# Expert blocks of a top-2 mixture: first weights as the stationary operand in plain fp32 instead of three split products

## The chip, the cores and the metric

One core of a Trainium2 chip runs one program. The metric is the device time of one execution in microseconds (us). Engines are called PE (TensorE), PEld (its weight loads), DVE (VectorE), ACT (ScalarE), POOL (GpSimd) and SP (the engine whose queue issues most DMAs).

## The reference

x has 2 batches of 1024 tokens with 128 channels. Four layers are added to it in turn, each fed with its own layer norm:

```
x = x + attn_a(layernorm(x))     # causal, 16 heads of 8, ALiBi, over all 1024 tokens
x = x + ffn(layernorm(x))
x = x + attn_b(layernorm(x))     # 8 heads of 16 in shifted windows of 64, its output doubled
x = x + ffn(layernorm(x))
```

ffn is a mixture of 8 experts of which each token takes 2:

```
scores = x @ Wr.T + br;  idx = top_k(scores + biases_N, 2);  val = softmax(scores)[idx], normalised to sum 1
h = x @ Wl1[n] + bl1[n]                    # 128 -> 512; a = h[:256], b = h[256:]
y = (silu(a) * b) @ Wl2[n] + bl2[n]        # 256 -> 128
out = sum of val * y over the two experts of the token
```

## The kernel before

**Order of the whole.** Attention A is worked off in 8 units (2 batches x 4 groups of heads) by the list `ORDER`, in which every engine finds its own part. `BESIDE_A` puts work of the first mixture layer beside units 5 to 7: norms, router, `ROUTE` (the two picks), `RANK` and `SLOTS` (where each token's row goes), and the scatter of batch 0 (`SCATTER_SOME`). Then comes `moe(0)`, then attention B by `B_PLAN`, then `moe(1)`.

**Mixture.** A dispatch d is one batch in one layer (d = 0, 1 in `moe(0)`, 2, 3 in `moe(1)`). Its 2048 token copies are sorted by expert into 23 blocks of 128 rows in HBM. POOL scatters them with 16 indirect DMAs (L998), SP loads the blocks back (L895), the blocks go through their expert, SP stores each block of results (L900), POOL gathers them with 16 indirect DMAs (L1008), and DVE adds them with their weights (`COMBINE`, L1449).

**Steps.** `moe_plan` (L185) is a list of steps for the 46 blocks of a layer with other work beside them: `FINISH` (the end of attention A), norms and router of the second batch at steps 2 to 5, `ROUTE` at 5 to 9, `EXP` at 7, `RANK` at 10, `SLOTS` at 11 to 14, `SCATTER` at 12, `WEIGH` at 15 and 16, the load of the second batch at 21, the gathers of the first at 26, its `COMBINE` at 34 and 40. Each engine goes through this list in order. DVE takes 4 small operations at each `ROUTE`, `SLOTS` or `WEIGH`. The scatter of the second batch waits for the 8th operation of `SLOTS` (L686).

**One block** (`block_step`, L1955), 2 or 3 steps from end to end: PE turns the rows (`turn_rows`, L1943). ACT copies them rounded to fp32r (`high_rows`, L1253) and DVE takes the rest (`low_rows`, L1542). The rows are the stationary operand. PE adds in one bank of 512 columns the bias (a bf16 product of 3 rows of ones with the bias in three bf16 parts, L1966), high rows times low weights (L1974), high times high (L1978) and low times high (L1987). ACT takes silu of 256 columns (L1259), DVE multiplies (`gate`, L1549), PE turns the two halves of the product (L1946), ACT copies them (`hidden_copy`, L1265), PE multiplies by the second weights in plain fp32 (`down`, L1952, two matmuls) and adds the second bias (L1990), and ACT copies the result (`y_copy`, L1272). PE picks the expert's weights by a slice whose start is in a register (`of_expert`, L1931).

**What the splits need.** In units 5 and 6 ACT rounds eight pieces of the first weights (L1222) and POOL subtracts (L1062); `w_piece_at` (L792) places them. At slot 8 of unit 7 POOL splits the biases into three parts (`split_biases`, L974 to L983). SP stores them as rows (L880), behind a wait in its loop over the row maxima:

```
if n == 2 * (GROUPS + 3) + 1:
    sp.wait_ge(s_bias_cut, 1)
    for k in range(PARTS):
        sp.dma_start(bias_rows[k:k + 1], biases_cut[:, k, :]).then_inc(s_bias, 16)
sp.wait_ge(s_ring2_read, RING2["MAX", u, half] + 1)
```

After this wait SP issues the DMAs of the second half's maxima of unit 7 (L883), for which PE's score products (L1751) wait (L1746). POOL also masks the diagonal tiles of attention A (L971), in its own order behind the scatters.

## Time and profile before

| what | value |
|---|---|
| median of 3 runs | 713.45 us (710.99 to 720.55) |
| the profiled execution's own time | 714.16 us |
| its span in the profile | 712.4 us |
| PE busy | 552.3 us (78%) |
| DVE busy | 393.8 us (55%) |
| ACT busy | 363.6 us (51%) |
| POOL busy | 231.5 us (33%) |

The profile is of one execution. A busy PE is not PE at its peak: matmuls overlap, and the starts of two rows say more than the length of one. PE's clock is granted at one of two levels, 2.4 or 1.2 GHz; a granted clock of 1.00 is the first, 0.50 the second. Times in rows are us from the span's start, and means are in ns.

### The profile page before, as it was taken

The page shows a single profiled execution, that of the slowest core. Times are in us where ns is not written, and L with a number is a line of the kernel's source. Part 1 is how long each engine was busy: PE and PEld are TensorE (multiplying, and loading weights), DVE is VectorE, ACT ScalarE, POOL GpSimd, SP SyncE. Part 2 cuts the span into 40 slices and gives each one's busy share as a digit, 9 for nine tenths or more (in the row PEclk, how much of TensorE's full clock was granted, in tenths as well). Part 3 has the DMA queues.
Part 4 walks back from the last instruction along what each step waited for, and adds up shares of the span by engine and source line. Part 5 has one row for each costly group of instructions (what it writes and reads, how often), then busy time and mean ns, then how long its engine had stood idle before and what let it go on. Part 6 is the DMA issues. An engine that isn't in the chain of part 4 may idle for free.

```text
span 712.4 us, 12330 instructions
## 1 busy us (share of the span) xinstructions
PE 552.3 (78%) x3928; PEld 298.5 (42%) x3928; DVE 393.8 (55%) x919; ACT 363.6 (51%) x874; POOL 231.5 (33%) x317
## 2 busy tenths in 40 slices
PE   1788888888979872879987999866964599699920
PEld 1243323323333320147655666423443266466620
DVE  3797888888886971044541256747764255224402
ACT  1557777777776752643642556633430265345510
POOL 1334213213182477012170530530007203526034
PEclk9998999999999997796995999978885599889975
DMA  6435661082120000300123220110001301323112
GB/s 132 128 105 90 172 171 55 2 136 102 49 60 2 4 34 29 85 4 13 31 82 100 64 54 27 42 27 1 2 1 45 100 21 50 116 64 84 56 41 66
DMA packets 59837, 43.54 MB, mean 61 GB/s; under 512 B 7820, under 2 KB 56364, under 8 KB 59764
## 3 DMA queue, kind: packets, MB, share of 16 engines
q1 hardware_dynamic: 55680, 34.36, 19.2%
q0 software_dynamic: 4096, 8.40, 4.1%
q8 instruction: 35, 0.57, 0.4%
q14 instruction: 26, 0.21, 0.1%
HBM read 21.93 MB, written 20.58 MB: 60 GB/s over the span
## 4 chain that ended last, share of the span: by engine, by line
PE 46%; issue 19%; POOL 14%; ACT 8%; DVE 7%; DMA 4%; SPq 2%; POOLq 0%; ACTq 0%; DVEq 0%
PE ps L1770 9%; POOL expert_rows L998 8%; PE ps L1751 6%; ACT probs L1146 6%; PE ps L1952 4%; POOL block_rows L1008 4%; PE ps L1946 3%; PE ps L1966 3%; PE ps L1716 3%; DVE tile_max L1386 3%; PE ps L1943 2%; PE ps L1974 2%; PE ps L1987 2%; PE ps L1978 2%; PE ps L1990 1%
## 5 line engine op out<-in xcount | busy, mean ns | idle before, releaser
L1146 ACT ACTIVATE probs<-ps 128x512 f32<-128x512 f32 (+1 forms) x320 | 155.3, 560 | 80.4 <-PE ps L1751 80.2
L1386 DVE TENSOR_REDUCE tile_max<-ps 128x2 f32<-128x1024 f32 (+1 forms) x144 | 171.7, 1221 | 33.5 <-PE ps L1730 25.4
L1751 PE MATMUL ps<-stacked_k_q 54*128 54x512 bf16 (+3 forms) x384 | 84.8, 343 | 32.7 <-ACT probs L1146 18.3
L1549 DVE TENSOR_TENSOR hidden<-ps,silu 128x256 f32<-128x256 f32 x92 | 39.0, 424 | 117.6 <-ACT silu L1259 117.4
L1008 POOL DMA_INDIRECT block_rows<-expert_results,slot x64 | 60.9, 951 | 104.4 <-DMA expert_results<-y_s 85.6
L998 POOL DMA_INDIRECT expert_rows<-x_normed,slot x64 | 63.0, 985 | 96.0 <-DVE slot L686 51.6
L1770 PE MATMUL ps<-probs,v_ones 128*9 128x512 f32 (+3 forms) x768 | 80.6, 509 | 8.2 <-ACT ctx_s L1154 5.0
L1952 PEld LDWEIGHTS ps<-w_s,hidden_t 128*128 128x128 f32 x368 | 73.3, 204 | 13.4 <-issue 4.9
L971 POOL TENSOR_SCALAR_AFFINE_SELECT probs<-probs 128x512 f32<-128x512 f32 x64 | 40.0, 638 | 118.3 <-ACT probs L1146 118.1
L1716 PE MATMUL ps<-stacked_k_q 51*128 51x512 bf16 (+3 forms) x384 | 68.8, 338 | 11.0 <-DVE tile_max L1386 7.6
L1952 PE MATMUL ps<-w_s,hidden_t 128*128 x368 | 74.5, 289 | 3.4 <-ACT y_s L1272 3.2
L1751 PEld LDWEIGHTS ps<-stacked_k_q 54*128 54x128 bf16 x384 | 23.3, 94 | 118.9 <-ACT probs L1146 86.0
L1265 ACT COPY hidden_t<-ps 128x256 f32<-128x256 f32 x92 | 34.4, 373 | 63.3 <-PE ps L1946 63.1
L1946 PE MATMUL ps<-ident_s,hidden 128*128 128x128 f32 x184 | 57.0, 314 | 0.2 <-ACT hidden_t L1265 0.2
L1943 PE MATMUL ps<-ident_s,block_rows 128*128 128x128 f32 x92 | 32.0, 348 | 29.5 <-DMA block_rows<-expert_rows 27.7
L1259 ACT ACTIVATE silu<-ps 128x256 f32<-128x256 f32 x92 | 35.4, 385 | 37.2 <-PE ps L1987 37.0
L1542 DVE TENSOR_TENSOR block_t_lo<-ps,block_t_hi 128x128 fp32r<-128x128 f32 x92 | 26.7, 290 | 39.1 <-ACT block_t_hi L1253 33.4
L1974 PE MATMUL ps<-w_lo,block_t_hi 128*128 x92 | 47.3, 515 | 0.0
L1978 PE MATMUL ps<-w_hi,block_t_hi 128*128 x92 | 47.0, 511 | 0.0
L1987 PE MATMUL ps<-w_hi,block_t_lo 128*128 x92 | 46.7, 508 | 0.0
L1253 ACT CAST block_t_hi<-ps 128x128 fp32r<-128x128 f32 x92 | 24.5, 266 | 33.6 <-PE ps L1943 32.3
L583 POOL TENSOR_TENSOR rstd<-var_eps,minus_half 128x4 f32<-128x4 f32 x12 | 12.3, 1024 | 82.0 <-DVE var_eps L557 68.8
(176 smaller groups left out, 847.0 us busy)
## 6 DMA issues: line engine op xcount, KB each, us to landing
qk_parts<-scratch SPq DMA_DIRECT2D x48, 128.0 KB, 2.4
expert_results<-y_s SPq DMA_DIRECT2D x92, 64.0 KB
expert_rows<-zeros SPq DMA_DIRECT2D x2, 1472.0 KB, 9.6
stacked_k_q<-qk_parts SPq DMA_DIRECT2D x8, 288.0 KB, 9.6
scratch<-in_wl SPq DMA_DIRECT2D x1, 2048.0 KB, 9.7
block_rows<-expert_rows SPq DMA_DIRECT2D x4, 512.0 KB, 6.1
block_rows<-expert_rows SPq DMA_DIRECT2D x4, 448.0 KB, 5.0
stacked_k_q<-qk_parts SPq DMA_DIRECT2D x16, 96.0 KB, 2.6
```

The lines of the kernel that those rows point to most:

```text
L998: nc.gpsimd.indirect_dma_start(xd[b], bass.IndirectOffsetOnAxis(ap=slot_s[:, b, k, t:t + 1], axis=0), xn[:, b * BTILES + t, :], None).then ...
L1008: nc.gpsimd.indirect_dma_start(block_rows[b][:, k * BTILES + t, :], None, yd[b], bass.IndirectOffsetOnAxis(ap=slot_s[:, b, k, t:t + 1], ax ...
L1146: nc.scalar.activation(probs[:, k % PROBS, h, 0:w], ps[:, ring2_bank(entry), 0:w], ACT.Exp, scale=A_SCALE).then_inc(s_ring2_read, 1)
L1386: nc.vector.tensor_reduce(dst, src, AX.X, ALU.max, negate=True).then_inc(s_ring1_read, 1)
L1716: ins = nc.tensor.matmul(ps[:, bank + g, at:at + w], q_rows[b][rows, i // QT, pair, i % QT * P:(i % QT + 1) * P], k_rows[b][rows, pair, ke ...
L1751: ins = nc.tensor.matmul(ps[:, ring2_bank(entry), at:at + w], k_rows[b][rows, 2 * hg + l, j * P:(j + 1) * P], q_rows[b][rows, c, 2 * hg + ...
L1770: ins = nc.tensor.matmul(ps[32 * h:32 * h + VCOLS, 6, q:q + w], v_s[:, b * TILES + j, hg * GROUP + h, :], probs[:, k % PROBS, h, at:at + w ...
L1946: return nc.tensor.transpose(ps[:, 4, f * P:(f + 1) * P], hidden[:, k % 2, f * P:(f + 1) * P], ident_s[:])
L1952: return nc.tensor.matmul(ps[:, 5, 0:P], hidden_t[:, k % 2, f, :], flat(of_expert(w2_s, k)[:, :, f, :]), start=f == 0, stop=False)
L1974: nc.tensor.matmul(dst, xh[:, n, :], flat(of_expert(w1_lo, u)), start=False, stop=False)
L1978: nc.tensor.matmul(dst, xh[:, n, :], flat(of_expert(w1_hi, u)), start=False, stop=False)
L1987: nc.tensor.matmul(dst, xl[:, n, :], flat(of_expert(w1_hi, u)), start=False, stop=True).then_inc(s_up, 1)
```

## The change

The first weights are the stationary operand, in plain fp32, in four tiles of 128 columns; the turned rows are the moving one. So the products come out turned, and the turning of the product before the second weights is gone. A stationary operand is read from a fixed place: ACT copies the silu half of the expert's weights and DVE the factor half into `w1_block` (`place_weights`), two steps ahead. The first bias is then one number for each partition: silu takes it as its bias, `gate` adds it in the same instruction; both work on 128 columns, twice a block. These bias columns (`b1_block`) are picked for each block by three more DVE operations at the end of `SLOTS` (on 192, 768 and 768 elements). The second bias is added by DVE as it copies the result (`results`, in place of ACT's `y_copy`). All splits go: `low_rows`, the rounding and subtracting of the weights, `split_biases` and SP's wait for it. `down` follows its block by 2 steps instead of 3. DVE takes 6 small operations at a place instead of 4 (2 in attention A, as before), so `ROUTE` ends at step 7, and `RANK`, `SLOTS` and `SCATTER` each come 2 steps earlier. ACT and DVE load the experts of a dispatch into registers, as PE did.

```diff
-            (6, 4): [("EXP", 0)], (6, 5): [("RANK", 0)],
-            (7, 8): [("SPLIT", 0)]}
+            (6, 4): [("EXP", 0)], (6, 5): [("RANK", 0)]}
...
-for _n in range(8):
+for _n in range(9):
     BESIDE_A.setdefault((6, 7 + _n), []).append(("SLOTS", 0))
...
-HIDDEN_LAG, DOWN_LAG, X_AHEAD = 2, 3, 2
+DOWN_LAG, X_AHEAD = 2, 2
...
-    for k in range(5):
+    for k in range(3):
         beside.setdefault(5 + k, []).append(("ROUTE", d + 1))
     beside[7].append(("EXP", d + 1))
-    beside[10] = [("RANK", d + 1)]
-    beside[11] = [("SLOTS", d + 1)]
-    beside[12] = [("SLOTS", d + 1), ("SCATTER", d + 1)]
-    beside[13] = beside[14] = [("SLOTS", d + 1)]
-    beside[15] = beside[16] = [("WEIGH", d + 1)]
+    beside[8] = [("RANK", d + 1)]
+    beside[9] = [("SLOTS", d + 1)]
+    beside[10] = [("SLOTS", d + 1), ("SCATTER", d + 1)]
+    beside[11] = beside[12] = [("SLOTS", d + 1)]
+    beside[13] = beside[14] = [("WEIGH", d + 1)]
...
-                if n == 2 * (GROUPS + 3) + 1:
-                    sp.wait_ge(s_bias_cut, 1)
-                    for k in range(PARTS):
-                        sp.dma_start(bias_rows[k:k + 1], biases_cut[:, k, :]).then_inc(s_bias, 16)
...
+            chain.add(nc.vector.tensor_tensor(of_block[:], ended[:, :, 0:EXPERTS], ended[:, :, 1:EXPERTS + 1], ALU.subtract))
...
+            chain.add(nc.vector.tensor_tensor(b1_pick[:], of_block[:].unsqueeze(1).to_broadcast(picks_shape),
+                                              b1_s[:].unsqueeze(2).to_broadcast(picks_shape), ALU.mult))
...
+            nc.vector.tensor_reduce(b1_block[:, d % 2], b1_pick[:], AX.X, ALU.add).then_inc(s_b1, 1)
...
+            def place_weights(k):
...
+                if k >= W_BUFS:
+                    act.wait_ge(s_up_a, k - W_BUFS + 1)
+                nc.scalar.copy(w1_block[:, k % W_BUFS, 0:HID], flat(of_expert(w1_s, packs, k)[:, :, 0:HID])).then_inc(s_w1_a, 1)
...
+                for f in range(HALF_TILES):
+                    nc.scalar.activation(silu_s[:, k % 2, f, :], ps[:, UP_BANKS[k % 2][0], f * P:(f + 1) * P], ACT.Silu,
+                                         bias=b1_block[:, d % 2, f, i:i + 1]).then_inc(s_silu, 1)
...
-                        for stage, ahead in ((hidden_copy, -HIDDEN_LAG), (silu, 0), (y_copy, -DOWN_LAG), (high_rows, X_AHEAD)):
+                        for stage, ahead in ((silu, 0), (rows_copy_t, X_AHEAD), (place_weights, X_AHEAD)):
...
-                    for _ in range((4 if n else 2) if name == kind else 99):
+                    for _ in range((6 if n else 2) if name == kind else 99):
...
+                for f in range(HALF_TILES):
+                    dve.wait_ge(s_silu, HALF_TILES * k + f + 1)
+                    nc.vector.scalar_tensor_tensor(
+                        out=hidden[:, k % HIDDEN_BUFS, f, :], in0=ps[:, UP_BANKS[k % 2][1], f * P:(f + 1) * P],
+                        scalar=b1_block[:, d % 2, HALF_TILES + f, i:i + 1], in1=silu_s[:, k % 2, f, :],
+                        op0=ALU.add, op1=ALU.mult).then_inc(s_gate, 1)
...
+                nc.vector.tensor_tensor(y_s[:, k % Y_BUFS, :], ps[:, 5, 0:P], flat(of_expert(b2_s, packs, k)), ALU.add)\
+                    .then_inc(s_y_c, 1)
...
+                nc.vector.tensor_copy(w1_block[:, k % W_BUFS, HID:2 * HID], flat(of_expert(w1_s, packs, k)[:, :, HID:2 * HID]))\
+                    .then_inc(s_w1_b, 1)
...
-                        for stage, ahead in ((gate, 0), (low_rows, X_AHEAD)):
+                        for stage, ahead in ((gate, 0), (results, -DOWN_LAG), (place_weights, X_AHEAD)):
...
+            def up(k, c):
+                bank = UP_BANKS[k % 2][c // HALF_TILES]
+                return nc.tensor.matmul(ps[:, bank, c % HALF_TILES * P:(c % HALF_TILES + 1) * P],
+                                        w1_block[:, k % W_BUFS, c * P:(c + 1) * P], x_t[:, k % X_BUFS, :],
+                                        start=True, stop=True)
...
                 if u is not None:
...
+                    pe.wait_ge(s_bt_c, u + 1)
+                    pe.wait_ge(s_w1_a, u + 1)
                     if u >= 2:
+                        pe.wait_ge(s_silu, HALF_TILES * (u - 1))
+                    for c in range(HALF_TILES):
+                        ins = up(u, c)
+                    ins.then_inc(s_up_a, 1)
+                    if u >= 2:
+                        pe.wait_ge(s_gate, HALF_TILES * (u - 1))
+                    pe.wait_ge(s_w1_b, u + 1)
+                    for c in range(HALF_TILES, UP_TILES):
+                        ins = up(u, c)
+                    ins.then_inc(s_up_b, 1)
                 if d is not None:
...
                     if d:
                         pe.wait_ge(s_y_c, d)
...
+                    for f in range(HALF_TILES):
+                        pe.wait_ge(s_gate, HALF_TILES * d + f + 1)
+                        ins = down(d, f)
+                    ins.then_inc(s_down, 1)
                 if x is not None:
                     turn_rows(x)
```

## Rows read from the trace of the kernel before

**Rows 1.** PE's timeline: start, length, engine, line, [idle before it <- what ended it].
```profile
285.63 0.61 PE L1751 MATMUL ps<-stacked_k_q 54*128 54x512 bf16 x2 [12.42 <-DMA stacked_k_q<-max_t]
```

**Rows 2.** Timeline of ACT and of SP's queue.
```profile
269.02 0.25 ACT L1136 COPY max_t<-ps 48x128 bf16<-48x128 bf16 x1
...
280.79 2.10 SPq L880 DMA_DIRECT2D expert_bias_rows<-expert_biases_parts  x3
282.93 1.53 SPq L883 DMA_DIRECT2D stacked_k_q<-max_t  x2
```

**Rows 3.** Timeline of POOL and PE around the scatter of batch 0.
```profile
260.19 0.65 POOL L971 TENSOR_SCALAR_AFFINE_SELECT probs<-probs 128x512 f32<-128x512 f32 x1
...
260.99 1.76 PE L1770 MATMUL ps<-probs,v_ones 128*9 128x512 f32 x8 [2.54 <-POOL probs L971]
```

**Rows 4.** Stretches of attention A: an ordinary unit, unit 5, unit 6.
```profile
89.60:117.20 27.60, 24.17 (x244) 8.59 (x242) 22.84 (x25) 20.28 (x45) 6.68 (x17) 1.00 0.43 117
203.40:233.00 29.60, 24.71 (x221) 9.37 (x221) 21.08 (x34) 19.39 (x43) 14.84 (x22) 0.94 0.12 36
233.00:262.00 29.00, 22.00 (x212) 7.64 (x204) 25.74 (x42) 19.69 (x44) 17.82 (x26) 0.99 0.06 19
```

**Rows 5.** PE's timeline: the same instruction of successive steps.
```profile
355.75 0.33 PE L1943 MATMUL ps<-ident_s,block_rows 128*128 128x128 f32 x1
356.01 0.39 PE L1966 MATMUL ps<-expert_bias_rows,ones 3*128 x1
...
358.00 0.33 PE L1943 MATMUL ps<-ident_s,block_rows 128*128 128x128 f32 x1
...
377.86 0.48 PE L1943 MATMUL ps<-ident_s,block_rows 128*128 128x128 f32 x1 [6.30 <-DMA block_rows<-expert_rows]
...
381.77 0.47 PE L1943 MATMUL ps<-ident_s,block_rows 128*128 128x128 f32 x1
```

**Rows 6.** Stretch after the pause: the eighth value is the granted clock.
```profile
378.00:390.00 12.00, 12.00 (x38) 7.65 (x38) 2.15 (x6) 3.87 (x12) 0.00 (x0) 0.50 0.37 104
```

**Rows 7.** PE's timeline: four plain fp32 matmuls in a row, and what follows.
```profile
312.40 1.05 PE L1792 MATMUL ps<-attn_a_weights,ctx_t 128*128 128x128 f32 x8
313.39 0.39 PE L1966 MATMUL ps<-expert_bias_rows,ones 3*128 x1
```

**Rows 8.** Groups of instructions: busy us and mean ns, idle before them.
```profile
L1952 PEld LDWEIGHTS ps<-w_s,hidden_t 128*128 128x128 f32 x368 | 73.3, 204 | 13.4 <-issue 4.9
...
L1259 ACT ACTIVATE silu<-ps 128x256 f32<-128x256 f32 x92 | 35.4, 385 | 37.2 <-PE ps L1987 37.0
...
L1542 DVE TENSOR_TENSOR block_t_lo<-ps,block_t_hi 128x128 fp32r<-128x128 f32 x92 | 26.7, 290 | 39.1 <-ACT block_t_hi L1253 33.4
...
L1253 ACT CAST block_t_hi<-ps 128x128 fp32r<-128x128 f32 x92 | 24.5, 266 | 33.6 <-PE ps L1943 32.3
```

**Rows 9.** DVE's timeline: one combine.
```profile
414.94 2.31 DVE L1449 SCALAR_TENSOR_TENSOR x_rolled<-block_rows,pick_weight,x_rolled 128x128 f32<-128x128 f32 x8
```

**Rows 10.** DVE's timeline: first pick operation and slots, in both layers.
```profile
332.88 0.23 DVE L615 TENSOR_TENSOR route<-ps,br_s 128x64 f32<-128x64 f32 x1 [0.92 <-PE ps L1832]
...
353.01 0.17 DVE L686 CAST slot<-pick_probability 128x16 int32<-128x16 f32 x1
...
578.28 0.23 DVE L615 TENSOR_TENSOR route<-ps,br_s 128x64 f32<-128x64 f32 x1 [0.20 <-PE ps L1832]
...
596.89 0.17 DVE L686 CAST slot<-pick_probability 128x16 int32<-128x16 f32 x1
```

**Rows 11.** DVE and POOL at the same time, three places.
```profile
248.71 1.29 POOL L1062 TENSOR_TENSOR w_lo<-scratch,w_hi 128x512 fp32r<-128x512 f32 x1 [2.33 <-ACT w_hi L1222]
...
248.73 1.30 DVE L688 TENSOR_SCALAR small<-small 128x8 f32<-128x8 f32 x1
...
455.44 0.91 DVE L1535 TENSOR_SCALAR b_k_masked<-bk_s,mask_s 128x512 f32<-128x512 f32 x2
...
455.50 0.98 POOL L1008 DMA_INDIRECT block_rows<-expert_results,slot  x1 [0.30 <-issue]
```

More of the change, by code:

```diff
@@ L693, in slot_steps @@
             chain.settle()
-            chain.add(nc.vector.tensor_tensor(ended[:, :, 0:EXPERTS - 1], end[0:1, 0:EXPERTS - 1].unsqueeze(1).to_broadcast(ends_shape),
+            if d == 0:
+                dve.wait_ge(s_ended, 1)
+            chain.add(nc.vector.tensor_tensor(ended[:, :, 1:EXPERTS], end[:, 0:EXPERTS - 1].unsqueeze(1).to_broadcast(ends_shape),
                                         starts.unsqueeze(2).to_broadcast(ends_shape), ALU.is_le))
             yield
-            yield from fold(chain, experts_f[:].rearrange("p a b -> p (a b)"), ended[:], ALU.add)
+            yield from fold(chain, experts_f[:].rearrange("p a b -> p (a b)"), ended[0:1, :, 1:EXPERTS], ALU.add)
             chain.settle()
@@ L710, in weight_steps @@
             dve.wait_ge(s_rexp, d + 1)
[L711 removed]
+            dve.wait_ge(s_b1, d + 1)
             chain.settle()
@@ L783, in load_w2 @@
                              wl2[:, f * P:(f + 1) * P, :].rearrange("n h d -> h n d")).then_inc(s_w2, 16)
-        W_PIECES = EXPERTS
-        def w_piece(m):
-            return scratch[:, m, :], w1_hi[:, m, :], w1_lo[:, m, :]
-        def w_piece_at(u, sl):
-            s, l = divmod(sl, 2)
-            plain = [t for t in range(N_STEPS) if t not in DIAG]
-            if u > GROUPS and l == 0 and s in plain:
-                m = (u - GROUPS - 1) * len(plain) + plain.index(s)
-                return m if m < W_PIECES else None
-            return None
         @block.sync
@@ L1057, in _ @@
                     mask_of(u, n // 2)
-                if kind == "S2" and w_piece_at(u, n) is not None:
-                    m = w_piece_at(u, n)
-                    raw, hi, lo = w_piece(m)
-                    pool.wait_ge(s_whi, m + 1)
-                    nc.gpsimd.tensor_tensor(lo, raw, hi.bitcast(F32), ALU.subtract).then_inc(s_wlo, 1)
             def b_constants():
@@ L1217, in _ @@
                         exps(u, s, h)
-                    m = w_piece_at(u, n)
-                    if m is not None:
-                        act.wait_ge(s_w1, 16)
-                        raw, hi, _ = w_piece(m)
-                        nc.scalar.copy(hi, raw).then_inc(s_whi, 1)
                 if kind == "MAX":
@@ L1951, in down @@
             def down(k, f):
-                return nc.tensor.matmul(ps[:, 5, 0:P], hidden_t[:, k % 2, f, :], flat(of_expert(w2_s, k)[:, :, f, :]),
-                                        start=f == 0, stop=False)
+                return nc.tensor.matmul(ps[:, 5, 0:P], hidden[:, k % HIDDEN_BUFS, f, :], flat(of_expert(w2_s, packs, k)[:, :, f, :]),
+                                        start=f == 0, stop=f == HALF_TILES - 1)
             def block_step(m, step):
-                u, h = block_at(m, step, 0), block_at(m, step, -HIDDEN_LAG)
```

208 lines of the change are left out of this document (90 added, 118 removed).

## The prediction

> **What bounds the kernel now.** I read the page first (busy shares, then its chain), then the waits (who waited for whom), the stretches stage by stage, and the timelines. Three things are to be seen. In attention A PE once stands still for 12.4 us, until a DMA of the row maxima lands [rows 1]. ACT had copied these maxima at 269.27, but SP issued the DMA at 282.93 [rows 2]: it waited for the split biases, which POOL makes in its own order behind scatters. In units 5 and 6 attention takes 29.6 and 29.0 us where an ordinary unit takes 27.6 [rows 4]; there POOL's mask came so late that PE was idle for 2.54 us [rows 3]. In the expert steps PE never rests: the same instruction comes back every 2.25 us (355.75 to 358.00), and after the pause in which the second batch is scattered and loaded every 3.91 us (377.86 to 381.77) [rows 5], where the granted clock is 0.50, the level of 1.2 GHz [rows 6]. The other engines wait: ACT's silu for PE's last product [rows 8]. So the 92 blocks are bound by PE, except where POOL's 16 scatters and a load (from 353.01 to 377.86, 24.9 us [rows 5, 10]) hold the second batch of each layer.
>
> **The change, part by part.** The sum is made against the profiled execution's 714.16 us; the median is 0.7 lower.
>
> (a) SP's wait. The bias split is gone, so SP can issue the maxima at about 269.3. Two issues take 1.53 [rows 2], and PE went on 1.2 us after them, at 285.63 [rows 1]; so the maxima would be there at about 272. PE began to wait at 285.6 - 12.4 = 273.2. So the whole 12.4 goes. Late next is nothing of the maxima: what follows is ACT's exponentials, as in other units. The scatter of batch 0 must still be over before the blocks start; it gets earlier too, since POOL loses the splits. Bounds: 10 to 13.
>
> (b) Units 5 and 6. Eight roundings by ACT and eight subtractions by POOL go, and the units stand 2.0 and 1.4 us above an ordinary one, 3.4 in all. Against it, unit 6 gets three more DVE operations; by two picks of 64 elements at 0.23 [rows 10] and by a column rate as in the other rows they are about 0.3 + 0.9 + 0.9 = 2.1 us. But DVE also loses stalls such as the 1.30 us of an operation on 8 elements beside POOL's subtraction [rows 11]. I take 3.0; bounds 0 to 5 (the whole 3.4, and some delay of masks behind scatters).
>
> (c) PE's step. Before: 2.25. After: four matmuls for the first weights, two for the second, all plain fp32 with 128 moving columns, and one turn. Four such matmuls in a row took 313.39 - 312.40 = 0.99, 0.25 each [rows 7]; the turn has a slot of 356.01 - 355.75 = 0.26 [rows 5]. 6 x 0.25 + 0.26 = 1.76 is the lower end. The upper end: a plain fp32 matmul has two weight loads of 0.204 each [rows 8]; were they never hidden, 6 x 0.41 + 0.26 = 2.72. The nearest row is the run of four, of the same shape, so I take 1.85, a little above the lower end for the three joins in a step. That saves 0.40 of 2.25, 18%, and I take the same share at the lower clock.
>
> (d) ACT's step. It loses two copies of 256 and 128 columns and gains a second silu and a weight copy. Silu of 256 takes 0.385 and a copy of 128 takes 0.266 [rows 8], so 0.12 per 128 columns over a fixed part: two silus 0.54, one row copy 0.27, 256 weights about 0.39, in sum 1.20, with some register work before the dynamic slice (no row of ACT shows it; 0 to 0.3). That fits in 1.85. It is in order: the row copy waits for PE's turn at the end of the step, then weights, then silu of the next block, which ends about 1.7 us after the turn began. `gate`, `results` and `down` follow a step later, with some 0.8 us to spare.
>
> (e) DVE's step. Before: 0.29 for the low rows [rows 8] and some 0.13 more for the product on twice the columns, 0.7 in all. After: two gates at about 0.31 (a three-operand instruction on 128 columns takes 2.31 / 8 = 0.29 in a row [rows 9]), results 0.29 (as the operation on 128 columns from PSUM [rows 8]), weights 0.30 (two copies of 512 columns take 0.91 [rows 11]; for 256 the bounds are 0.2 and 0.45). Sum 1.2, 1.3 with the hops. Per step that leaves 0.55 us instead of 1.5 for everything beside. Six pick operations cost 1.5, so at such steps DVE, not PE, sets the pace, at about 2.8 us.
>
> (f) From the router to the slots. Before: 353.01 - 332.88 = 20.1 us in the first layer and 596.89 - 578.28 = 18.6 in the second [rows 10]. Going through steps 5 to 10 with (c) to (e), with ACT's two table loads around the softmax as now and `RANK` after step 8, I get 15 to 16. Since the scatter and the load behind it keep their 24.9 us, a gain here counts in full: 4 in each layer, bounds 0 and 6. Before this, in the first layer norms and the end of attention A load DVE nearly fully; there (c) and (e) cancel: 0, bounds -3 and +3. In the second layer five steps gain 0.4 each: 2.
>
> (g) The second batch, 23 blocks each time. In the first layer about 4 steps of 3.9 and 19 of 2.25 make 58.4; 18% is 10.5; `down` one step earlier gives 0.7. What DVE does beside now stalls PE: two combines of 2.31 [rows 9] with statistics and norms behind them overrun the 0.55 per step and the spare time by about 3.7. Net 7.5. In the second layer, with the combines alone (2.4) and fewer slow steps, 10.2 + 0.7 - 2.4 = 8.5. Bounds for each: 0 and 12. The batch ahead of each hides behind POOL's scatter and gains nothing; PE's pause only gets longer.
>
> (h) At no cost: the new loads (they land while attention A runs), the register loads of ACT and DVE (before the blocks), the slot operations in attention B (behind the slots, beside the scatter). Uncovered, these last are 2 us. Attention B, gathers and stores do not change.
>
> Sum: 12.4 + 3.0 + 4 + 7.5 + (4 + 2) + 8.5 = 41.4. 714.2 - 41.4 = 672.8; against the median, 0.7 lower, 672. I say 673.
>
> **A rule against it.** POOL's descriptor work and DVE's copies run together at 455.4 to 456.5: two copies of 512 columns took 0.91 and POOL's instruction 0.98, with the 0.30 of idle time before it that all have. But a DVE operation beside POOL's subtraction took its whole 1.29 [rows 11]. So either could be the pattern for the new fp32 copies from SBUF to SBUF; the nearer row says no harm. The Trainium skill, "SBUF — State Buffer", section "Who interferes with whom", says that a DVE copy in a two-port mode and a GpSimd operation exclude each other for the whole instruction, and its box on DVE blocking DMA says that such a copy starves the writing of descriptors. By that rule the scatters would stretch; it is the second rival.
>
> **Rivals.** *No gain per step (0.17).* DVE or ACT becomes the bound at about 2.25, since DVE's work nearly doubles and all its beside-work lies in the way. For it: (e). Against: both are under 1.4 us by rows. Then (g) and the 2 of the second layer go, (a), (b) and some 4 of (f) stay: 714 - 15.4 - 4 = 695.
>
> *The copies and POOL exclude each other (0.12).* In the two scatter stretches of about 13 new steps each a copy of 0.3 would delay POOL: 2 x 4 = 8. Beside the gathers of 16 x 1.28 us it would be DVE that waits up to 0.96 for each copy: its step becomes 2.26, and 10 steps lose 0.4 each, twice: 8. 673 + 16 = 689.
>
> *The stall of (a) stays (0.07).* Were the maxima held by something else, the masks behind POOL's scatters for one: 673 + 12 = 685. Against it: the copy at 269.02 is there, and only SP's three bias DMAs stand between.
>
> *Slower (0.05).* The weight loads of plain fp32 are not hidden, since each of the six matmuls has new weights and only 128 columns to hide behind. At 0.41 each the step is 2.72: 92 x 0.47 = 43 lost, 15.4 of (a) and (b) won: 742. It decides from a step of 2.25 + 15.4 / 92 = 2.42 on, a matmul of 0.36. Against it is the run at 0.25.
>
> *More (0.08).* PE's step is 1.76, the stalls of (g) do not come, (f) gives 6: about 655.
>
> **How the numbers follow.** The forecast (0.51) holds 664 to 682 by its own bounds. Taking in the rule on copies, the stall that stays and most of "no gain", the range is 658 to 698; left out are the slower case and the ends. A measurement of this kernel tells about 2% (14 us) from no change, which is 699: faster are the forecast, the first three rivals nearly whole and "more", 0.88; within 2% the rest of "no gain", 0.07; slower 0.05.
>
> **What would show it.** Right: no wait of PE for the maxima over 1 us; units 5 and 6 at 27 to 28; turns every 1.85 us before and after the scatter of the second batch at full clock and about 3.2 at the half; 15 to 16 us from the first pick to the slots; scatters at 1.28 us a piece as before; short waits of PE at the combines. Wrong: turns at 2.2 or more with DVE or ACT named as what ends PE's idle time (first rival), with no idle time on PE (slower); DVE copies of 0.5 us and more, or POOL's pieces above 1.4 (the rule).

## The result and the profile after

| | before | after |
|---|---|---|
| median, same chip | 712.51 us (4 runs, 710.99 to 720.55) | 650.8 us (4 runs, 644.45 to 653.53) |
| ratio, 95% interval | | 0.911 (0.902 to 0.919) |
| profiled execution, its span | 714.16, 712.4 us | 650.11, 648.1 us |

The change wins 62 us where 41 were forecast, and the time lies below the range. To see where the 64.3 us between the two spans came from, both traces are cut at the same events. An event is the start of the named instruction; a last result counts at its end. The ratio of a run here and below is formed from executions within 1.5% of the fastest of their kernel, the others being counted as slow, which matters in experiments 1 and 11.

| stretch | before | after | won | forecast |
|---|---|---|---|---|
| start to ACT's last copy of maxima | 269.02 | 266.35 | 2.7 | 3.0 (b) |
| to the first turn of a block | 39.4 | 25.2 | 14.2 | 12.4 (a) |
| to the first pick operation, layer 1 | 24.5 | 24.0 | 0.5 | 0 |
| pick to slots, layer 1 | 20.1 | 12.5 | 7.6 | 4 (f) |
| slots to the second batch's first turn | 24.9 | 25.2 | -0.3 | 0 |
| from there to its last result | 69.4 | 53.3 | 16.0 | 7.5 (g) |
| attention B | 112.4 | 113.8 | -1.4 | 0 |
| first turn to first pick, layer 2 | 18.6 | 15.3 | 3.3 | 2 (f) |
| pick to slots, layer 2 | 18.6 | 12.5 | 6.1 | 4 (f) |
| slots to first turn of the last batch | 24.6 | 25.1 | -0.6 | 0 |
| from there to its last result | 61.9 | 45.6 | 16.2 | 8.5 (g) |
| rest | 29.1 | 29.0 | 0.0 | 0 |

Attention B's 1.4 us say nothing: in the kernels below that are built on the changed one, where it is the same code, it took 109.8 to 114.7. Of the 23 us that were not foreseen, 16 are in the second batches and 7 between router and slots. The groups of the page after:

```profile
PE 484.1 (75%) x4019; PEld 297.1 (46%) x4020; DVE 435.6 (67%) x1115; ACT 350.3 (54%) x866; POOL 217.6 (34%) x306
...
L1943 PE MATMUL ps<-block_t,w_of_block 128*128 128x128 f32 x736 | 106.2, 291 | 0.6 <-issue 0.6
...
L1534 DVE SCALAR_TENSOR_TENSOR hidden<-ps,b_of_block,silu 128x128 f32<-128x128 f32 x184 | 55.9, 345 | 53.8 <-ACT silu L1258 32.1
...
L1948 PE MATMUL ps<-w_s,hidden 128*128 x368 | 64.2, 299 | 24.1 <-DVE y_s L1544 23.6
...
L1544 DVE TENSOR_TENSOR y_s<-ps,b_s 128x128 f32<-128x128 f32 x92 | 26.0, 283 | 8.0 <-PE ps L1948 7.6
L1555 DVE COPY w_of_block<-w_s 128x256 f32 x92 | 27.8, 303 | 4.9 <-issue 4.2
```

PE hardly ever waits ahead of the products with the first weights (0.6 us). The new wait is that of `down` for DVE's results, 23.6 us over 92 blocks. One step of PE, as its timeline has it, answers to [rows 5]:

```profile
363.55 0.27 PE L1939 MATMUL ps<-ident_s,block_rows 128*128 128x128 f32 x1
363.66 1.06 PE L1943 MATMUL ps<-block_t,w_of_block 128*128 128x128 f32 x8
364.55 0.70 PE L1948 MATMUL ps<-w_s,hidden 128*128 x4
365.09 0.27 PE L1939 MATMUL ps<-ident_s,block_rows 128*128 128x128 f32 x1
```

Read the starts. The step is 365.09 - 363.55 = 1.54 us, not 1.85. The turn's slot is 0.11. The four products are eight records (x8) in 364.55 - 363.66 = 0.89: 0.111 a record, 0.223 a product. The two of `down` take 0.54 instead of 0.45, so one join of 0.09 is in the step. Other steps are 1.45 and 1.49 long.

The start of the second batch and one combine, in the timelines of PE and DVE:

```profile
353.24 0.48 PE L1939 MATMUL ps<-ident_s,block_rows 128*128 128x128 f32 x1 [5.02 <-DMA block_rows<-expert_rows]
...
356.07 0.42 PE L1939 MATMUL ps<-ident_s,block_rows 128*128 128x128 f32 x1
...
377.52 1.06 PE L1943 MATMUL ps<-block_t,w_of_block 128*128 128x128 f32 x8
380.25 0.71 PE L1948 MATMUL ps<-w_s,hidden 128*128 x4 [1.67 <-DVE y_s L1544]
```
```profile
376.76 2.32 DVE L1436 SCALAR_TENSOR_TENSOR x_rolled<-block_rows,pick_weight,x_rolled 128x128 f32<-128x128 f32 x8
379.11 0.61 DVE L1534 SCALAR_TENSOR_TENSOR hidden<-ps,b_of_block,silu 128x128 f32<-128x128 f32 x2
379.64 0.28 DVE L1544 TENSOR_TENSOR y_s<-ps,b_s 128x128 f32<-128x128 f32 x1
379.84 0.28 DVE L1555 COPY w_of_block<-w_s 128x256 f32 x1
```

Behind the rest of 5.02 us the step is 2.83 us, and the stretch view gives the clock (the eighth value): 0.52, then 1.00.

```profile
352.00:358.00 6.00, 4.76 (x23) 4.76 (x24) 1.20 (x4) 2.40 (x8) 0.00 (x0) 0.52 0.91 252
...
362.00:380.00 18.00, 16.43 (x142) 16.01 (x140) 14.02 (x52) 12.71 (x44) 12.56 (x13) 1.00 0.32 86
```

The combine holds DVE from 376.76 to 379.11, and PE's `down` stands for 1.67 us until the results of the block before are out; the step takes 3.38. The combine's eight operations follow each other 0.26 to 0.38 us apart with no wait longer than 0.04 between them. The DVE rows give DVE's step too: 0.53 for two gates, 0.20 from the results to the copy, some 0.3 for the copy and the hop, 1.0 to 1.1 in all. The lengths of the rows (0.35, 0.35, 0.28, 0.30) add up to 1.3, which is what the prediction used.

The wait for the maxima is gone. SP issues them 0.28 us behind ACT's copy, where it took 13.9 [rows 2]:

```profile
266.35 0.25 ACT L1124 COPY max_t<-ps 48x128 bf16<-48x128 bf16 x1
```
```profile
266.63 1.44 SPq L888 DMA_DIRECT2D stacked_k_q<-max_t  x2
```

The slots answer to [rows 10]: 12.54 us in the first layer.

```profile
315.52 0.22 DVE L626 TENSOR_TENSOR route<-ps,br_s 128x64 f32<-128x64 f32 x1 [0.35 <-PE ps L1838]
```
```profile
328.06 0.18 DVE L698 CAST slot<-pick_probability 128x16 int32<-128x16 f32 x1
```

### The profile page after: what moved, and what is told of

It is laid out like the page before. It is cut to its first block, busy times and chain, and to the rows that moved or that the text cites. A ratio compares the mean times of both kernels' runs of the same rounds, so it can differ in the third digit from the quotient of the medians.

```text
span 648.1 us, 12868 instructions
## 1 busy us (share of the span) xinstructions
PE 484.1 (75%) x4019; PEld 297.1 (46%) x4020; DVE 435.6 (67%) x1115; ACT 350.3 (54%) x866; POOL 217.6 (34%) x306
## 4 chain that ended last, share of the span: by engine, by line
PE 41%; issue 21%; POOL 14%; DVE 10%; ACT 8%; DMA 5%; SPq 1%; DVEq 0%; POOLq 0%; ACTq 0%
PE ps L1776 11%; POOL expert_rows L994 8%; PE ps L1757 7%; PE ps L1943 6%; ACT probs L1134 5%; PE ps L1948 4%; POOL block_rows L1004 4%; PE ps L1722 4%; DVE tile_max L1373 2%; DVE x_rolled L1436 2%; DMA x_rolled<-in_x 1%; PE ps L1736 1%; DMA block_rows<-expert_rows 1%; DMA expert_rows<-x_normed,slot 1%; PE ps L1939 1%
## 5 line engine op out<-in xcount | busy, mean ns | idle before, releaser
L1943 PE MATMUL ps<-block_t,w_of_block 128*128 128x128 f32 x736 | 106.2, 291 | 0.6 <-issue 0.6
L1943 PEld LDWEIGHTS ps<-block_t,w_of_block 128*128 128x128 f32 x736 | 98.2, 207 | 1.3 <-issue 1.3
L1534 DVE SCALAR_TENSOR_TENSOR hidden<-ps,b_of_block,silu 128x128 f32<-128x128 f32 x184 | 55.9, 345 | 53.8 <-ACT silu L1258 32.1
L1948 PE MATMUL ps<-w_s,hidden 128*128 x368 | 64.2, 299 | 24.1 <-DVE y_s L1544 23.6
L1236 ACT COPY block_t<-ps 128x128 f32<-128x128 f32 x92 | 24.4, 266 | 83.0 <-PE ps L1939 82.9
L1948 PEld LDWEIGHTS ps<-w_s,hidden 128*128 128x128 f32 x368 | 50.9, 200 | 30.0 <-issue 29.4
L1258 ACT ACTIVATE silu<-ps,b_of_block 128x128 f32<-128x128 f32 x184 | 57.2, 362 | 4.9 <-PE ps L1943 4.9
L1939 PE MATMUL ps<-ident_s,block_rows 128*128 128x128 f32 x92 | 27.2, 295 | 24.1 <-DMA block_rows<-expert_rows 23.0
L1248 ACT COPY w_of_block<-w_s 128x256 f32 x92 | 37.4, 406 | 3.5 <-PE ps L1943 2.0
L594 POOL TENSOR_TENSOR rstd<-var_eps,minus_half 128x4 f32<-128x4 f32 x12 | 12.3, 1025 | 70.7 <-DVE var_eps L568 55.8
L1436 DVE SCALAR_TENSOR_TENSOR x_rolled<-block_rows,pick_weight,x_rolled 128x128 f32<-128x128 f32 x64 | 18.8, 347 | 21.0 <-DMA block_rows<-expert_results,slot 20.7
L1544 DVE TENSOR_TENSOR y_s<-ps,b_s 128x128 f32<-128x128 f32 x92 | 26.0, 283 | 8.0 <-PE ps L1948 7.6
L1555 DVE COPY w_of_block<-w_s 128x256 f32 x92 | 27.8, 303 | 4.9 <-issue 4.2
```

The costliest lines, as they stand in the source:

```text
L1258: nc.scalar.activation(silu_s[:, k % 2, f, :], ps[:, UP_BANKS[k % 2][0], f * P:(f + 1) * P], ACT.Silu, bias=b1_block[:, d % 2, f, i:i + 1] ...
L1534: nc.vector.scalar_tensor_tensor(out=hidden[:, k % HIDDEN_BUFS, f, :], in0=ps[:, UP_BANKS[k % 2][1], f * P:(f + 1) * P], scalar=b1_block[: ...
L1943: return nc.tensor.matmul(ps[:, bank, c % HALF_TILES * P:(c % HALF_TILES + 1) * P], w1_block[:, k % W_BUFS, c * P:(c + 1) * P], x_t[:, k % ...
L1948: return nc.tensor.matmul(ps[:, 5, 0:P], hidden[:, k % HIDDEN_BUFS, f, :], flat(of_expert(w2_s, packs, k)[:, :, f, :]), start=f == 0, stop ...
```

## The experiments

Twelve kernels were run, each beside the kernel before on the same chip (its medians: 713.1 to 714.5). The open questions were: is the step's price the product's or a join's; is it PE or DVE that sets the step; what of the second batches' gain is the step and what the clock; is (a) SP's order alone; and does (f) come from the plan.

**1. The kernel before, its bias rows issued after the maxima.**

```
-                if n == 2 * (GROUPS + 3) + 1:
-                    sp.wait_ge(s_bias_cut, 1)
-                    for k in range(PARTS):
-                        sp.dma_start(bias_rows[k:k + 1], biases_cut[:, k, :]).then_inc(s_bias, 16)
                 sp.wait_ge(s_ring2_read, RING2["MAX", u, half] + 1)
                 for g in range(2):
...
+                if n == 2 * (GROUPS + 3) + 1:
+                    sp.wait_ge(s_bias_cut, 1)
+                    for k in range(PARTS):
+                        sp.dma_start(bias_rows[k:k + 1], biases_cut[:, k, :]).then_inc(s_bias, 16)
```

> The kernel before, with one thing moved: SP waits for the split biases and issues their three DMAs after the last maxima instead of ahead of them; everything else, the split on POOL too, stays. Theory (part (a) of the prediction): this order alone made the 12.4 us of PE's wait for the maxima; the wait goes, from ACT's last copy of the maxima to the first turn of a block it is about 27 us instead of 39.4, and the time is about 700. Rival 1 (masks or scatters on POOL hold the unit just as long): the wait changes its name and the time stays at 712. Rival 2 (the split on POOL itself costs as well, since the changed kernel won 14.2 us in this stretch and not 12.4): the stretch falls to about 27, not to the 25.2 of the changed kernel.

Measured: ratio 0.987 (0.982 to 0.993), about 9 us, with ten runs spread from 698.2 to 710.6. Over all ten the median is 708.8, 4.6 us below the 713.4 of the kernel before. The wait is not in the list of PE's waits any more, and from the last copy of the maxima to the first turn it is 24.1 us instead of 39.4: 15.3 won, more than the 12.4 of the wait, and a shorter stretch than the 27 expected. So SP's order alone made the wait, and neither the masks nor POOL's split held the maxima. The clock, in stretches of the kernel before and of this one, was higher without the wait, which fits the 3 us beyond it:

```profile
250.00:300.00 50.00, 29.05 (x208) 7.90 (x206) 16.01 (x29) 23.86 (x51) 27.30 (x33) 0.76 0.18 53
```
```profile
250.00:300.00 50.00, 37.52 (x289) 14.02 (x289) 19.75 (x38) 32.11 (x71) 29.50 (x37) 0.97 0.18 53
...
300.00:342.00 42.00, 39.02 (x177) 27.23 (x176) 19.98 (x76) 17.91 (x50) 5.22 (x7) 0.72 0.06 17
```

The clock was 0.76 with the wait and 0.97 without. But the execution that was profiled, one of the longer ones at 710.2 us, gave most of it back: the 42 us to the slots ran at 0.72 (0.87 in the kernel before from 300 to 353), and the slow steps behind its two rests were five each instead of four and two. Why the lower clock fell there was not found. So the stretch shows what the wait held up; how much of it stays in the total is not shown by this trace.

**2. The changed kernel with the plan of before for the routing.**

```
-    for k in range(3):
+    for k in range(5):
         beside.setdefault(5 + k, []).append(("ROUTE", d + 1))
     beside[7].append(("EXP", d + 1))
-    beside[8] = [("RANK", d + 1)]
+    beside[10] = [("RANK", d + 1)]
+    beside[11] = [("SLOTS", d + 1)]
...
-                    for _ in range((6 if n else 2) if name == kind else 99):
+                    for _ in range((4 if n else 2) if name == kind else 99):
```

> The changed kernel with the plan of before for the routing of the second batch: four operations per step instead of six, ROUTE beside steps 5 to 9, RANK beside 10, SLOTS from 11 on, WEIGH beside 16 and 17. Theory (part (f)): the tighter plan is what brings the slots early, because each step carries its 1.3 us of DVE work with it; with the old plan two to three more steps lie between the first pick operation and the slots, 12.5 becomes 15 to 16 us in each layer, all of it counts, and the time is 656 to 658. Rival (DVE does the same operations in any case and is the bound here, so that the order costs nothing): 12.5 stays within 1 us and the time is 651.

Measured: 662.2 us, ratio to the kernel before 0.929 (0.924 to 0.935). First pick to slots: 319.60 to 336.77, 17.2 us, and 16.3 in layer 2, instead of 12.5 and 12.5. PE's rests for DMAs grew from 23.0 to 32.4 us. So 8.4 us of the gain are the plan; what is left of (f) here, 20.1 to 17.2 and 18.6 to 16.3, is the shorter step. The time is above the 656 to 658 expected. Between the two spans, 10.6 us apart, 3.7 more lie at the end of attention A, where the granted clock was 0.67 from 270 to 280 and 0.99 in the changed kernel, and the plan changes nothing there; the second batch of layer 1 was 2.3 shorter, 1.5 of it in its last step (2.30 us at a clock of 1.00, where the changed kernel's execution took 3.82 at 0.58).

**3. Combines in four steps.**

```
+    for k in range(4):
+        kind = "COMBINE" if k == 3 else "COMBINE_STEPS"
+        beside[34 + k], beside[40 + k] = [(kind, 2 * d)], [(kind, 2 * d + 1)]
```

> The changed kernel, with each combine of eight operations beside the blocks given out in four steps, two operations per step, and in the first layer the statistics that follow moved behind it by three steps. Theory (part (g)): the stalls come because 2.3 us of DVE work in one step overrun the 0.2 us that DVE has to spare; in four steps the spare time is used four times, and two operations of 0.53 leave 0.3 per step, so that a combine costs about 1.3 instead of 1.9: 2 to 3 us in all over four combines, 648. Rival 1 (a step has no spare time of DVE at all): the same 650.8. Rival 2 (the stalls come from waits inside the combine, not from its length): they go wholly, 643.

Measured: 642.9 us, ratio 0.902 (0.893 to 0.912). The steps at the combines are 1.5 to 1.6 us long instead of 3.4, PE's wait for DVE's results fell from 23.6 to 15.9 us, and the second batches fell by 5.1 and 3.0. So the stalls went almost wholly. That is the number of the second rival (643), but not its mechanism: in the changed kernel the eight operations of a combine stood back to back (x8 in 2.32 us above), with no wait among them to take away. The rival that a step has no spare time is out, and the theory's own size was too small: DVE has 0.4 to 0.5 us to spare in a step, not 0.2, so two operations of 0.53 nearly fit.

**4 and 5. PE kept at work before the second batch.**

```
+                if k and i == 0 and d % 2:
+                    pe.wait_ge(s_bt_c, k)
+                    for _ in range(WARM):
+                        nc.tensor.transpose(ps[:, 3, 0:P], ident_s[:], ident_s[:])
```

> The changed kernel, with 40 transposes of the identity (work without use) issued by PE ahead of its wait for the rows of each second batch, some 4.5 us of its 5.0 us of rest. Theory: the two steps of 2.83 and 2.77 us behind the wait run at a granted clock of 0.50 because PE rested before them; without the rest they take 1.5 as the others, 2.6 us are won in each layer and the time is 645 to 646. Rival 1 (the lower clock comes from the burst of the load, a DMA share of 0.9 at that place, or whatever PE does): clock 0.50 and steps of 2.8 as now, 651. Rival 2 (the transposes take more than the rest and push the second batch back): later first turn, 652 and more.

This kernel held 90 transposes, not the 40 of its expectation. Measured: 657.9 us. They took 9.8 us, and from the slots to the second batch it was 4.4 us longer in both layers, as the second rival has it. But the clock answered the question: 1.00 where it had been 0.52, under the same burst of the load (DMA share 0.94), and the next steps took 1.45 and 2.24 us.

```profile
352.00:358.00 6.00, 6.00 (x57) 6.00 (x56) 0.00 (x0) 0.00 (x0) 0.00 (x0) 1.00 0.94 254
358.00:362.00 4.00, 3.69 (x31) 3.31 (x30) 1.60 (x6) 2.19 (x8) 0.00 (x0) 1.00 0.03 10
```

With 40 of them:

> The changed kernel with 40 transposes of the identity (work without use) ahead of PE's wait for the rows of each second batch. The kernel before this one (after_warm_pause) held 90 of them, not the 40 that its expectation names; at 0.109 us each they took 9.8 us, filled the rest of 5.0 us and pushed the second batch back by 4.9 us in each layer, and the steps behind them ran at 1.45 to 1.5 us and a granted clock of 1.00. With 40 they take 4.4 us, less than the rest. Theory: first turn of the second batch as in the changed kernel (353.2), no step of 2.8 us behind it, 2.5 us won in each layer, 645 to 646. Rival (the little rest that is left, or the burst of the load, still lowers the clock): steps of 2.8, 651.

Measured: 641.7 us, ratio 0.899 (0.892 to 0.905). The first two steps are 1.51 and 2.26 instead of 2.83 and 2.77 in layer 1, and 1.51 and 2.24 instead of 2.83 and 2.03 in layer 2. That is 1.8 and 1.1 us, 2.9 in all, and not the 2.5 in each layer that were expected. The second batches won 3.3 and 1.1 us, but 1.5 of the 3.3 is the last step again (2.30 us at 1.00 instead of 3.82 at 0.58); experiment 2 shows the same there without any transposes. The rest of the 9 is in places that they don't touch (attention B was 4 us shorter in this execution). The second step stays at 2.25, at full clock; that ACT and DVE have to fill their pipeline anew would explain it, but was not tried.

**6. The same in the kernel before** (50 transposes ahead of the rest of 6.3 us).

> The kernel before with 50 transposes of the identity (5.5 us of work without use) ahead of PE's wait for the rows of each second batch, where PE rests 6.3 us. Theory: the 4.3 steps of 3.91 us in the first layer and the 2.6 in the second become steps of 2.25, which wins 1.66 for each, 11 us in all, so about 701; then a part of the 16 us that the change won in each second batch (4.0 and 2.3 us of it) is the shorter stretch at the lower clock, not the shorter step. Rival (in the kernel before the clock falls there whatever PE did ahead of it): steps of 3.91 as now, 712.

Measured: 704.6 us, ratio 0.986 (0.979 to 0.993). From the first on, the steps of both second batches take 2.25 to 2.28 (one of 3.05 at the end of layer 1 was there before); the second batches fell by 6.9 and 3.6 us, 10.5 in all. In the timeline:

```profile
376.03 0.33 PE L1948 MATMUL ps<-ident_s,block_rows 128*128 128x128 f32 x1 [0.65 <-DMA block_rows<-expert_rows]
...
378.31 0.33 PE L1948 MATMUL ps<-ident_s,block_rows 128*128 128x128 f32 x1
...
380.56 0.33 PE L1948 MATMUL ps<-ident_s,block_rows 128*128 128x128 f32 x1
```

So the lower clock behind the rest had cost 7.0 and 3.5 us before the change. After it, the first two steps are 2.6 and 1.9 us longer than two of 1.5 (2.83, 2.77 and 2.83, 2.03); by experiment 5, 1.8 and 1.1 of this are the clock, and 0.75 is there at full clock too. The difference to before, 4.4 and 1.6 us, belongs to the change's gain, and no step of the prediction had it.

**7. Each product with the first weights twice.**

> The changed kernel with each of the four products of a block with the first weights made twice in a row (the second writes what the first wrote). This measures one plain fp32 product of 128 columns with other products around it. Theory 1 (its price is 2 records at 0.111 us, 0.223, with the weight loads hidden): the step of 1.45 to 1.54 becomes 2.34 to 2.43. Theory 2 (the prediction's 0.25): 2.45 to 2.54. Rival (the weight load is not hidden when the moving side is so short, 0.36 or more): 2.9 and more. The span grows by 60 to 70 us to about 715.

Measured: 693.9 us (one run). One step in PE's timeline:

```profile
380.90 0.27 PE L1939 MATMUL ps<-ident_s,block_rows 128*128 128x128 f32 x1
381.00 1.95 PE L1943 MATMUL ps<-block_t,w_of_block 128*128 128x128 f32 x16
382.79 0.61 PE L1948 MATMUL ps<-w_s,hidden 128*128 x4
383.24 0.27 PE L1939 MATMUL ps<-ident_s,block_rows 128*128 128x128 f32 x1
```

The step is 2.34 us, in nearly every step. Sixteen records take 1.79, 0.112 each: a product costs 0.223, and its new weights cost nothing more. Each record has a weight load of its own; from 380 to 400 the busy view has PE's weight loads at 19.9 of 20.0 us, and PE still without a gap. The slower rival of the prediction is thereby excluded, as is 0.25. (The span grew by 44 us, not the 60 to 70 expected: part of the longer step hides waits, and PE's wait for DVE's results fell from 23.6 to 4.2 us.)

**8. DVE's weight copy twice.**

> The changed kernel with DVE's copy of 256 weight columns made a second time in each step, into a buffer that nobody reads. Theory (PE sets the step of 1.5, DVE works 1.0 to 1.1 of it, since its operations follow each other 0.27, 0.27, 0.20 and 0.28 apart and the durations of 0.35 overlap): the step stays 1.5 where nothing else is beside it, and only the steps with pick operations and combines grow, 5 to 8 us in all. Rival (DVE's step is 1.3, the sum of its durations, as the prediction had it, and so nearly the bound): the step becomes 1.6 or more and the time 660 and more.

Measured: 658.5 us (one run). PE's turns in the second batch:

```profile
367.66 0.27 PE L1942 MATMUL ps<-ident_s,block_rows 128*128 128x128 f32 x1
...
369.20 0.27 PE L1942 MATMUL ps<-ident_s,block_rows 128*128 128x128 f32 x1
...
370.69 0.27 PE L1942 MATMUL ps<-ident_s,block_rows 128*128 128x128 f32 x1
```

1.54 and 1.49, as without the second copy. PE sets the step, and DVE has at least 0.2 to 0.3 us to spare. Where DVE has more to do the copy shows: steps at combines of 3.7 to 4.1 instead of 3.4, and 14.7 instead of 12.5 us from pick to slots in layer 1.

**9. Both edits of 3 and 5.**

> The changed kernel with both: combines in four steps, and 40 transposes ahead of the wait for the rows of each second batch. The two act at different places, so by the theory they add up: 642.9 less 5 is 638. Rival (the transposes gain nothing where they stand): 643.

Measured: 635.8 us (633.5 to 636.6), ratio 0.889 (0.883 to 0.896). The second batches fell from 53.3 and 45.6 to 47.1 and 41.0 us: 10.9 in all. Alone, the combines in four steps had won 8.1, and the transposes 2.9 in the steps that they touch.

**10. The picks at once, the softmax after the slots.**

```
+    beside[5] += [("ROUTE", d + 1)] * 3
+    beside[6] = [("RANK", d + 1)]
+    beside[7] = [("SLOTS", d + 1), ("SLOTS", d + 1), ("SCATTER", d + 1)]
+    beside[8] = [("SLOTS", d + 1), ("EXP", d + 1)]
```

> The changed kernel with the routing of the second batch drawn together: all 18 pick operations beside step 5, RANK beside 6, twelve slot operations beside 7 (with the scatter behind them), and the softmax with its two table loads of 1.28 us on ACT moved behind the slots, beside step 8. Theory (what counts between the first pick and the slots is the work of DVE that stands in between, and the steps of the blocks are a part of it; PE can afford to wait, since it rests 5.0 us before the second batch anyway): 12.5 us become about 9, of it 4.5 for the picks, one step of 1.5 to 2, 2.7 for the slots; the second batch starts 3.5 us earlier in each layer, PE's rest falls to between 0 and 2 us, and the time is 643 to 645. Rival (PE's own delay of about 4 us by the picks uses up the rest and more): no gain, 651 and more, with no rest of PE left.

Measured: 649.3 us (647.0 to 653.4), no difference to the changed kernel that can be told. First pick to slots fell to 9.1 and 8.9 us, as expected; slots to resumption rose from 25.2 and 25.1 to 28.4 and 27.7. Neither theory nor rival had this. PE still rested 3.5 us, and the clock behind it still fell (first steps of 2.83 and 2.77 in layer 1, 2.00 and 2.60 in layer 2). The last scatter instruction began at 343.10, and here is SP's queue:

```profile
346.92 1.81 SPq L903 DMA_DIRECT2D expert_results<-y_s  x2
348.85 1.48 SPq L898 DMA_DIRECT2D block_rows<-expert_rows  x3
```

The plan gives SP the load behind the store of step 21. The slots came earlier, that store didn't: a new wait in the place of the old.

**11. All three** (with 12 transposes).

> All three together: the picks at once as in after_picks_at_once, combines in four steps, and 12 transposes (1.3 us) ahead of the wait for the rows of each second batch, which is then short. Theory (each acts at its own place, and the clock holds where the rest is short): 635.8 of after_spread_warm less 7 for the earlier slots is 629. Rival (what is left of the rest is gone, so the transposes themselves are on the path, or the clock falls in spite of them): 635 and more.

Measured: 636.4 us (629.4 to 640.6), ratio 0.889 (0.880 to 0.898): no better than 9. The same load is issued at 349.43, from slots to resumption it is 28.8 and 27.9 us. Behind the transposes PE still rested 2.2 us in layer 1 and 2.3 in layer 2; the first step then ran at a clock of 1.00 (1.51 us) in the one and of 0.59 (2.48 us) in the other.

**12. Picks at once, combines in four steps, the load two steps earlier in SP's order, no transposes.**

```
-    beside[BLOCKS - 2] = [("LOAD", d + 1)]
+    beside[BLOCKS - 4] = [("LOAD", d + 1)]
```

> The changed kernel with the picks at once, combines in four steps, no transposes without use, and the load of the second batch's rows given to SP two steps earlier (beside step 19 instead of 21). In after_picks_at_once the scatter's last instruction began at 343.10, but SP issued the load at 348.85, behind the store of step 21, so that the 3.5 us won ahead of the scatter were lost again (slots to resumption 28.4 us instead of 25.2). Theory: SP's order is what held the load; it now goes out some 2.4 us behind the last scatter instruction, from the slots to the resumption it is 25 us again, PE rests less than 1 us there, the steps behind it run at 1.5 us without any transposes, and the time is 627 to 630. Rival 1 (the load waits for the scatter's data, not for its place in SP's order): 28.4 stays, 641. Rival 2 (stores that now stand behind the load hold back DVE's results and with them PE, 1 to 2 us per layer): 631 to 634.

Measured: 633.4 us (631.3 to 637.4), ratio 0.887 (0.880 to 0.893). From slots to resumption it is 26.4 and 24.9 us, and PE rests 1.03:

```profile
352.27 0.27 PE L1944 MATMUL ps<-ident_s,block_rows 128*128 128x128 f32 x1
...
355.00 0.33 PE L1944 MATMUL ps<-ident_s,block_rows 128*128 128x128 f32 x1 [1.03 <-DMA block_rows<-expert_rows]
...
356.52 0.27 PE L1944 MATMUL ps<-ident_s,block_rows 128*128 128x128 f32 x1
```

The next steps are 1.51 and 2.24 long with no transposes ahead of them, and the clock is 1.00 from 348 to 360. In the first layer SP was still a little late. The time is that of the second rival (631 to 634) and not the theory's 627 to 630, but the rival's mechanism is not in the trace: DVE never waits for a store, and PE's steps around the load take 1.5. The stretches between pick and last result fell by 8.5 and 7.1 us against the changed kernel; 4.8 us more at the end of attention A, at a clock of 0.67 from 260 to 280, stand against it in this execution. It beats the kernel before and the changed kernel, and does so by order alone. Its interval and that of 9 overlap.

## Why the prediction was right and wrong

**What bounds the kernel, and (a): right in the mechanism, short in size.** Experiment 1 shows that SP's three DMAs made the wait and that nothing was late next. The stretch gave 14.2 and 15.3 us against 12.4. The excess fits the clock that the standing PE had lost, but it is not secure: in the eleven executions of kernels built on the changed one, itself included, the stretch took 24.1 to 28.9 us, 26.0 on average. How much of it stays in the total is less sure still (about 9 us, 5 to 13, or 4.6 over all runs of experiment 1).

**(b)** came to 2.7 against 3.0. But this point lies anywhere from 263.1 to 268.1 in the same eleven executions, whose code up to there is the same, and at 267.3 to 269.0 in the three of kernels built on the one before. The means, 265.2 and 268.3, are 3.1 apart, which agrees with the forecast, but two single executions could not have shown it, and the ground of the forecast was wrong. The stretches of [rows 4] are less than a unit: 33 and 32 of ACT's exponentials (the `probs` instruction) begin in the two late ones, where a unit has 40. By ACT's last copy of `ctx_s` in each unit, units 5 and 6 took 34.8 and 34.3 us before and 35.3 and 32.2 after, where an ordinary one takes 27.6:

```profile
200.12 0.58 ACT L1154 COPY ctx_s<-ps 128x512 f32<-128x512 f32 x1
...
234.90 0.58 ACT L1154 COPY ctx_s<-ps 128x512 f32<-128x512 f32 x1
...
269.16 0.58 ACT L1154 COPY ctx_s<-ps 128x512 f32<-128x512 f32 x1
```
```profile
140.94 0.58 ACT L1142 COPY ctx_s<-ps 128x512 f32<-128x512 f32 x1
...
168.52 0.58 ACT L1142 COPY ctx_s<-ps 128x512 f32<-128x512 f32 x1
...
198.98 0.58 ACT L1142 COPY ctx_s<-ps 128x512 f32<-128x512 f32 x1
...
234.29 0.58 ACT L1142 COPY ctx_s<-ps 128x512 f32<-128x512 f32 x1
...
266.50 0.58 ACT L1142 COPY ctx_s<-ps 128x512 f32<-128x512 f32 x1
```

So the two stood 13.8 us above ordinary ones and not 3.4, and without the splits they still stand 12.3 above (8.0 to 13.0 in the eleven executions). The sign that was named, units 5 and 6 at 27 to 28, did not come. That the term's size is about right is luck; what makes these units long is mostly something else, and was not looked into.

**(c) is the step that failed: PE's step is 1.5 us, not 1.85.** The term was 6 x 0.25 + 0.26, plus 0.09. Experiment 7 puts the product at 0.223, not 0.25 (0.16 less over six), and the turn's slot is 0.11, not 0.26 (0.15 less); with one join of 0.09 that is 1.54. Both errors are of one kind: each price was read from a start to the next start, where the next instruction was another kind. In [rows 7] the x8 records stand 0.111 apart, the rest of the 0.99 is the join to the bf16 bias product behind them; in [rows 5] the turn is followed by that same product. The lower end of 1.76 was not a lower end, for it held 0.31 us of joins to a bf16 product that the new step doesn't have; without them it is 1.45, the shortest steps that the trace shows. Over a second batch of 22 steps, 0.74 instead of 0.40 per step is 16.3 us instead of 8.8.

**(d) and (e).** ACT fits, as said: in a step of 1.5 it waits 0.33 to 0.38 us for PE's turn. DVE's step was put at 1.2 to 1.3; the starts say 1.0 to 1.1, or 0.92 where other work follows at once, and experiment 8 shows that even 0.2 more leaves PE's step alone. The rival that DVE or ACT sets the step is out.

**(f) missed, 12.5 us instead of 15 to 16.** The gain was 7.6 and 6.1 us, above the upper bound of 6. Experiment 2 divides it: 4.6 and 3.8 by the tighter plan, 3.0 and 2.3 by shorter steps. Both terms were too small because the walk through the steps used 1.85 and 2.8 us. Such a step is set by DVE, as was said, but in layer 2 the gates of successive pick steps begin at 537.05 and 539.35: 2.30 us, of it 0.92 for the block's four operations (put at 1.3) and 1.38 for six picks (put at 1.5). That a gain here counts in full was right: the slots to the resumption kept 25 us.

**(g) missed, 16.0 and 16.2 instead of 7.5 and 8.5**, above its bound of 12. Cut by turns, the first layer gives 16.3 for the shorter step, 4.4 for fewer steps at the lower clock, and -6.5 for new stalls, with 1.9 at the end; the second 16.3, 1.6, -3.9 and 2.2. Of the -6.5, 1.5 is the lower clock in the last step of this one execution. The stalls were foreseen at their place; the other 5.0 and the 3.9 are larger than the 3.7 and 2.4 put for them. The equal share at the lower clock was wrong in two ways: the half-clock step fell from 3.91 to 2.83, 28%, and the count from four and a part to two.

**The rival of copies and POOL** is out: the scatter of the second batch took 20.14 us against 20.04 (353.95 to 373.99 before, 328.99 to 349.13 after), with DVE's copies at 0.30 beside it. In layer 2 it took 20.7 against 20.2, where the rival asked for 4 us in each, and POOL's gather instructions took 0.958 against 0.951 us. (The two operations that the prediction reads as copies in [rows 11] are multiplications by a mask, so they were a weaker witness than it took them for.) The Trainium skill, "SBUF — State Buffer", section "Who interferes with whom", has a copy of DVE in a two-port mode exclude a GpSimd operation; no run here names the mode in which the copies ran (256 columns passed in the 0.20 us that `results` takes for 128), and the measured durations decide.

"More" was the nearest of the cases, at 655, but for partly other reasons: it had the step at 1.76 and no stalls; the step is shorter still, and the stalls are there.

## What to carry to other kernels

Take an operation's price from starts inside a run of its own kind, and put the joins between kinds in a term of their own; a price read across a join counts it again each time. For an engine in a loop, add up the distances of starts, not the lengths of rows. And when a chain is made shorter, look at what the next engine has in its queue ahead of the handover: 3.5 us won by earlier slots were lost in SP's order until one line moved the load.

## What the runs showed of the hardware that was not expected

- A plain fp32 product of 128 x 128 with 128 moving columns cost two records of 0.111 us, with new weights each time, and a transpose of the same size one of 0.109. The Trainium skill, "TensorE: Matmul & The Clock Gate", section "Terms", calls transpose mode 4 times faster for FP32; here a transpose took half the time of a plain product.
- A rest of PE costs more than its own length. Behind 5.0 us of rest the next two steps ran at a clock of 0.5, behind 6.3 us in the kernel before the next four; with the rest filled, or cut to 1.0 us, all ran at 1.00. The Trainium skill, same page, section "HAM oscillation — how this bites in real kernels", describes PE falling to its lower clock while it waits for a DMA; by experiments 4, 6 and 12 the trace agrees. How many steps stay slow differed between executions of the kernel before and of experiment 1 (four and two, or five and five, behind rests of 6.0 to 6.3 us) and did not grow with the rest: behind 10.5 us in experiment 2 the first step ran at 0.50 and the second at 0.75, and behind 2.2 and 2.3 us in experiment 11 the first at 1.00 in one layer and 0.59 in the other. Where the lower clock falls at the end of attention A moved by some us from run to run. What decides all this stays open.
